# Attention scores of two images at once, in 32x32 pieces of the array, with a new order at the end of an eight-core vision kernel

## The chip, the cores and the metric

One Trainium2 chip, all eight NeuronCores, each with the same program and its own share of the queries and outputs. The metric is device microseconds of the slowest core. A core has TensorE (PE; its weight loads are listed as PEld), VectorE (DVE), ScalarE (ACT), GpSimd (POOL) and SyncE (SP), each with its own in-order list of instructions. They meet only through semaphores.

## The reference

16 images of 256x256 go through three parts: a wavelet stage with learned weights, causal attention with 16 heads of 16 features over the 256 rows of an image, and a gated recurrence over the 16 images, whose state is a 256x256 array.

```python
h = tok(x, ...)                                   # Haar split, weighted bands, merge
z = layernorm(h)
q, k, v = (einsum('oi,bsi->bso', W, z) for W in (Wq, Wk, Wv))
score = where(causal, einsum('bhnd,bhmd->bhnm', q, k) / 4, -inf)
h = h + einsum('oi,bsi->bso', Wo, softmax(score) @ v)
z = layernorm(h)
for xt in z:                                      # one step an image
    f, i = sigmoid(xt @ wf.T + c @ uf.T + bf), sigmoid(xt @ wi.T + c @ ui.T + bi)
    c = f * c + i * tanh(xt @ wc.T + c @ uc.T + bc)
h = h + tanh(z @ wo.T + c @ uo.T + bo)
```

## The kernel before

Every core computes the wavelet stage, K and V of all images. It owns 32 of the 256 queries of each image, and with them 32 rows of the output and 32 rows of the state.

**Steps.** The work is a software pipeline written out by hand. Step s issues, on every engine, parts of several images: for TensorE (`pe_program`, L135) Z of image s+2, K and V of image s+1 (L1185), transposes T of the probabilities of image s-1 (L1347), transposes TX of image s+2 (L1257), the scores of image s (S, L1332), wavelet rows Y of later images (up to step 9), and the products of the probabilities with V of image s-1 (PV, L1350). The other engines' loops (L528, L733, L1127) follow the same step number. From step 15 on, `drains(s)` hands over to shorter lists (`drain`, L691 and L1090).

**Attention.** 32 queries of 16 heads are 512 rows. A "unit" of 128 rows by 384 columns (the first 128 queries' half against 128 tokens, the second against 256) is one PSUM bank; an image has two, m = 0 and 1, eight heads each. `spread_q` (L924) writes the queries of eight heads along a block diagonal of 128x128, so that one product over all 128 features gives the scores of eight heads. Four matmuls an image (L1339, L1340). VectorE adds the mask and takes the row maximum (L968) and negates it (L972). ScalarE takes the exponential (L627) and normalises (L635), TensorE transposes, ScalarE copies (L600), and PV writes 32x32 blocks of which half are wanted. `take_attention` (L945) picks these with three instructions an image (L951, L957).

**Groups.** Images go through the output projection, residual, layer norm and gate products in groups, `BACK_GROUPS` (L42): images 0-3, 4-7, 8-10, 11-12, 13-15. A group that ends with image e gets WO and `add_attention` (L986, with L992 to L1001) in step e+2; its layer norm goes through GpSimd (L515) and ScalarE (L657); TX2 and the gate products FI, G and X come in step e+3, with `take_gates` on ScalarE (L665) or `take_last_gates` on VectorE (L1032).

**Scans.** The recurrence takes one image after another. `SCANS_AT` (L57) says in which step. A scan is 96 small bf16 products (SMALL, L1286 to L1289), two adds on VectorE (L1028, L1030), a tanh (L684), and the new state in three bf16 parts (`next_state`, L1054). Scans 12 to 15 sum in PSUM instead (PUT_X and STATE, L1300 to L1323), which drops the adds.

**What orders the work.** Each engine's list, nothing else: `xt_lo` (L983) frees TX for K of the next image, and stands on VectorE behind the row maxima of its step. The staging banks of PSUM go round in the order of the program (five of them, `stage_place`, L198). SyncE's and GpSimd's lists follow the same groups.

## Time and profile before

| | |
|---|---|
| median of 3 runs | 246.48 us (246.01 to 246.50) |
| the profiled execution | 246.07 us, span of its slowest core (core 0) 244.3 us |
| spans of the cores | 240.8 to 244.3 us |
| busy: TensorE, VectorE, ScalarE, GpSimd | 209.9, 192.7, 151.5, 117.8 us |
| weight loads of TensorE | 179.7 us |
| instructions | 7112 |

The span runs from the first to the last instruction of a core; what lies around it is 1.8 us here. Each row of a timeline is one instruction, or several of the same kind. A float32 matmul appears as two records. TensorE's records overlap, since matmuls are pipelined, so their lengths don't add up; the distance from one start to the next is the cost. "idle before" names the engine that released the wait.

### The profile page before, as it was taken

How to read it: one execution, taken by the hardware profiler on the slowest of the kernel's cores; microseconds unless marked ns; L12 is line 12 of the kernel's file. 1: busy time of each engine (PE TensorE's matmuls, PEld its weight loads, DVE VectorE, ACT ScalarE, POOL GpSimd, SP SyncE). 2: the span in 40 equal slices, each digit the busy share in tenths (PEclk: the TensorE clock that was granted, in tenths of full speed). 3: DMA queues.
4: the chain of work that ended last, by engine and by line, in shares of the span. 5: the costliest groups of instructions: out<-in, count | busy, mean ns of one | idle time of the engine just before them, and what ended most of it. 6: DMA issues, size and time to landing. Idle time of an engine off the chain costs nothing.

```text
span 244.2 us, 7112 instructions; the slowest of 8 cores (240.8 to 244.3 us)
## 1 busy us (share of the span) xinstructions
PE 209.9 (86%) x2480; PEld 179.7 (74%) x2480; DVE 192.7 (79%) x977; ACT 151.5 (62%) x493; POOL 117.8 (48%) x263
## 2 busy tenths in 40 slices
PE   8482777995998999799899999989999999888980
PEld 7241555873985886679798888989898999777870
DVE  1789884698999989989889999995686669854435
ACT  0151355765777995888689585968859566841012
POOL 0399019192939679988263843606744306001002
PEclk9999586798899999999999999999999999999996
DMA  6999910000000000000000000000000000000002
GB/s 147 319 298 327 363 42 15 1 7 0 8 0 9 4 6 5 1 8 7 3 7 3 8 4 7 5 3 8 4 5 4 8 3 0 4 3 3 3 3 86
DMA packets 4386, 10.62 MB, mean 43 GB/s; under 512 B 1408, under 2 KB 2688, under 8 KB 4096
## 3 DMA queue, kind: packets, MB, share of 16 engines
q1 hardware_dynamic: 3488, 9.80, 12.1%
q10 hardware_dynamic: 864, 0.37, 0.9%
q8 instruction: 20, 0.33, 0.6%
q14 instruction: 14, 0.11, 0.2%
HBM read 9.12 MB, written 0.52 MB: 39 GB/s over the span
## 4 chain that ended last, share of the span: by engine, by line
DVE 38%; PE 35%; ACT 11%; POOL 6%; issue 5%; DMA 3%; DVEq 0%; POOLq 0%
PE stage L1185 14%; DVE dot_junk L834 12%; ACT probs L627 5%; DVE scores L968 3%; DMA map_raw<-maps_in_d 3%; DVE q_diag L927 3%; PE small L1320 2%; PE scores L1340 2%; PE stage L1249 2%; PE stage L1201 2%; PE stage L1347 2%; PE small L1185 1%; PE small L1286 1%; POOL yh L456 1%; ACT yh L566 1%
## 5 line engine op out<-in xcount | busy, mean ns | idle before, releaser
L834 DVE CUSTOM_DVE_ANT_1 dot_junk<-yh,wmap 128x128 f32<-128x128 f32 (+1 forms) x144 | 46.1, 383 | 0.7 <-ACT yh L566 0.7
L627 ACT ACTIVATE probs<-scores,neg_max 128x128 f32<-128x128 f32 x64 | 26.4, 417 | 25.6 <-DVE neg_max L972 25.4
L467 POOL TENSOR_SCALAR var<-var 128x2 f32<-128x2 f32 x16 | 4.5, 278 | 63.5 <-ACT square_junk L609 63.4
L456 POOL TENSOR_SCALAR yh<-yh,band_s 128x64 f32<-128x64 f32 (+2 forms) x48 | 32.9, 702 | 0.0
L635 ACT ACTIVATE probs<-probs,row_inv_sum 128x128 f32<-128x128 f32 x64 | 23.9, 460 | 0.1
L1185 PE MATMUL stage<-xt_hi,wh_hi 128*128 128x256 f32 x64 | 20.4, 319 | 4.0 <-DVE xt_lo L983 4.0
L968 DVE CUSTOM_DVE_ANT_0 scores<-scores,const 128x128 f32<-128x128 f32 x64 | 21.7, 379 | 1.4 <-PE scores L1340 1.2
L1185 PE MATMUL stage<-wh_hi,xt_hi 128*128 128x256 f32 x64 | 19.3, 302 | 0.0
L1340 PE MATMUL scores<-k_t,q_diag 128*128 128x256 f32 x64 | 19.1, 380 | 0.0
L1185 PE MATMUL stage<-xt_lo,wh_hi 128*128 128x256 f32 x64 | 19.1, 298 | 0.0
L1185 PE MATMUL stage<-xt_hi,wh_lo 128*128 128x256 f32 x64 | 19.0, 297 | 0.0
L1201 PE MATMUL stage<-y,const 128*128 128x512 f32 x32 | 17.6, 639 | 1.2 <-DVE y L411 1.2
L1249 PE MATMUL stage<-yh,const 128*128 128x512 f32 x32 | 17.6, 637 | 1.2 <-ACT x_gate L677 1.2
L1185 PE MATMUL stage<-wh_hi,xt_lo 128*128 128x256 f32 x64 | 18.6, 290 | 0.0
L1185 PEld LDWEIGHTS stage<-xt_hi,wh_hi 128*128 128x128 f32 x64 | 13.1, 205 | 7.4 <-issue 3.9
L1185 PE MATMUL stage<-wh_lo,xt_hi 128*128 128x256 f32 x64 | 18.5, 288 | 0.0
L1286 PE MATMUL small<-c_parts,u_parts 128*128 128x64 bf16 x144 | 16.6, 190 | 0.9 <-issue 0.9
L1287 PE MATMUL small<-c_parts,u_parts 128*128 128x64 bf16 x144 | 16.6, 190 | 0.0
L1288 PE MATMUL small<-c_parts,u_parts 128*128 128x32 bf16 x144 | 16.5, 178 | 0.0
L1289 PE MATMUL small<-c_parts,u_parts 128*128 128x32 bf16 x144 | 16.4, 176 | 0.0
L517 POOL TENSOR_TENSOR ln<-ln,neg_half 128x1 f32<-128x1 f32 x5 | 3.0, 601 | 27.7 <-DVE ln L1001 27.7
L1286 PEld LDWEIGHTS small<-c_parts,u_parts 128*128 128x128 bf16 x144 | 13.8, 96 | 2.7 <-issue 2.6
(176 smaller groups left out, 736.8 us busy)
## 6 DMA issues: line engine op xcount, KB each, us to landing
xin<-x_in_d SPq DMA_DIRECT2D x8, 512.0 KB, 18.5
w_rest<-rest_in_d SPq DMA_DIRECT2D x1, 1280.0 KB, 17.3
w_ffn<-ffn_in_d SPq DMA_DIRECT2D x1, 1024.0 KB, 22.9
map_raw<-maps_in_d SPq DMA_DIRECT2D x1, 768.0 KB, 7.1
qkv_raw<-qkv_in_d SPq DMA_DIRECT2D x1, 768.0 KB, 11.6
const<-consts_in_d SPq DMA_DIRECT2D x1, 605.0 KB, 10.7
own<-xs SPq DMA_DIRECT2D x32, 16.1 KB, 1.8
out<-h SPq DMA_DIRECT2D x2, 128.0 KB, 1.8
```

The source lines that it names most:

```text
L456: last = pool.tensor_scalar(yh[:, at, :, first:end], yh[:, at, :, first:end], band_s[:, n, b:b + 1], None, ALU.mult)
L627: act.activation(probs[:, n % 2, m, first:end], scores[:, m, first:end], ACT.Exp, bias=neg_max[:, j:j + 1], accum_out=row_sum[:, j:j + 1]) ...
L635: act.activation(probs[:, n % 2, m, first:end], probs[:, n % 2, m, first:end], ACT.Copy, scale=row_inv_sum[:, j:j + 1]).then_inc(probs_rea ...
L834: dve.tensor_tensor_reduce(junk, yh[:, at, :, first:end], weights, 1.0, 0.0, ALU.mult, ALU.add, level_dots[:, n, 0:1] if col == 9 else dot ...
L968: last = dve.tensor_tensor_reduce(at, at, causal[:, first:end], 1.0, LOWEST, ALU.add, ALU.max, row_max[:, 2 * m + part:2 * m + part + 1])
L1185: last = pe.matmul(dst, lhs, rhs, start=(n == 0), stop=(n == len(terms) - 1))
L1201: pe.matmul(bank("Y", n), row_fwd, y[:, n % Y_RING].rearrange("p i c -> p (i c)"), start=True, stop=True)\
L1249: pe.matmul(bank("Z", n), row_inv, yh[:, at].rearrange("p i c -> p (i c)"), start=True, stop=True)\
L1286: pe.matmul(both, u_parts[:, 0, w, k, cols], two, start=(k == 0), stop=False)
L1287: pe.matmul(both, u_parts[:, 1, w, k, cols], two, start=False, stop=False)
L1288: pe.matmul(main, u_parts[:, 0, w, k, cols], c_parts[:, k, 2, :], start=False, stop=False)
L1340: pe.matmul(scores[:, m, P:SC_W], q_diag[:, n % 2, m, 1, :], k_t[:, n % 2, m, :], start=True, stop=True)\
```

## The change

**Scores by pieces.** A unit is now four heads of two images, still 128 rows. Unit n belongs to images 2(n//2) and 2(n//2)+1. Its 128 rows are four column pieces of the array (two halves of the features, two images), its two row pieces are two groups of 32 features (two heads each). Each matmul has 32 rows and 32 columns of weights; 16 of them a unit where an image had four. The spread queries shrink to 256 elements a pair and are written by one instruction.

**PV and heads by pairs.** PV of a pair runs in one go in every second step, with the same number of matmuls; `take_attention` handles a pair with three instructions. V gets a fourth buffer, K a third.

**Sign.** The query mask holds -1/4, the causal mask +1e30; VectorE takes the row minimum, which is the negated maximum, and the exponential has scale -1. L972 is gone.

**Groups and end.** Groups of 4, 4, 4, 2, 2. Scan 8 alone is in step 14, behind its scores; group 2's FI and G come in step 14 ahead of the transposes of unit 13. Everything behind step 14 is a list of its own on every engine; scans 9 and 10 keep the old form, 11 to 15 sum in PSUM, in the two banks of the scores, in turn. VectorE normalises unit 15 and takes the gates of groups 3 and 4.

```diff
-BACK_GROUPS = ((0, 4), (4, 4), (8, 3), (11, 2), (13, 3))
+BACK_GROUPS = ((0, 4), (4, 4), (8, 4), (12, 2), (14, 2))
-V_RING = 3
+V_RING = 4
+K_RING = 3
+HEAD_PAIRS = P // (2 * DH)
+QUADRANT = 2 * OWN_T
-SCANS_AT = {7: (0,), 8: (1,), 9: (2,), 10: (3,), 11: (4,), 12: (5, 6), 13: (7,), 14: (8, 9),
-            **{s: (s - 5,) for s in range(15, 21)}}
+SCANS_AT = {7: (0,), 8: (1,), 9: (2,), 10: (3,), 11: (4,), 12: (5, 6), 13: (7,), 14: (None, 8), 15: (9, 10)}
+EARLY_GATES_AT = 14
+FIRST_IN_PSUM = 11
+def pair_at(s):
+    return s // 2 - 1 if s >= 2 and s % 2 == 0 else None
 def pe_program():
...
         if to_gate is not None:
             jobs += [("TX2", to_gate)]
+        if s == EARLY_GATES_AT:
+            jobs += [("FI", to_gate), ("G", to_gate)]
         if attends(s - 1):
-            jobs += [("T0", s - 1), ("T1", s - 1)]
+            jobs += turned(s - 1)
...
-        if to_gate is not None:
+        if s == EARLY_GATES_AT:
+            jobs += [("X", to_gate)]
+        elif to_gate is not None:
             jobs += [("FI", to_gate), ("G", to_gate), ("X", to_gate)]
...
-        if attends(s - 1):
-            jobs += [("PV", s - 1)]
+        if pair_at(s) is not None:
+            jobs += [("PV", pair_at(s))]
+    jobs += [("WO", 3), ("SMALL", (15, 0)), ("S", 15)] + turned(14) + [("TX2", 3), ("SMALL", (15, 1))] + turned(15)
+    jobs += [("FI", 3), ("G", 3), ("PV", 7), ("X", 3), ("PUT_X", 11), ("STATE", 11), ("WO", 4), ("PUT_X", 12),
+             ("STATE", 12), ("TX2", 4), ("FI", 4), ("G", 4), ("PUT_X", 13), ("STATE", 13), ("PUT_X", 14), ("STATE", 14),
+             ("X", 4), ("PUT_X", 15), ("WARM", WARM_AFTER_LAST), ("STATE", 15)]
...
                 act.wait_ge(max_ready, 2 * n + m + 1)
-                    act.activation(probs[:, n % 2, m, first:end], scores[:, m, first:end], ACT.Exp,
+                    act.activation(probs[:, n % 2, m, first:end], scores[:, m, first:end], ACT.Exp, scale=-1.0,
...
+            normalise(14, 0)
+            normalise(14, 1)
+            exps(15, 0)
+            exps(15, 1)
+            gate_tanh(9)
+            take_probs_t(14)
+            apply_ln2(3)
+            take_xt2(3)
+            gate_tanh(10)
+            take_probs_t(15)
+            last_gate_tanh(11)
+            apply_ln2(4)
+            last_gate_tanh(12)
+            take_xt2(4)
+            for n in (13, 14, 15):
+                last_gate_tanh(n)
...
-            def spread_q(n):
-                for m in range(KT):
-                    last = dve.tensor_tensor(
-                        q_diag[:, n % 2, m].rearrange("p i (h q) -> p i h q", h=HPT),
...
+            def spread_q():
+                dve.tensor_tensor(
+                    q_diag[:, :, :, :].rearrange("p c i (h q) -> p (c i) h q", h=2),
+                    q_ps.rearrange("p m n (i q) -> p (m n i) q", i=TILES).unsqueeze(2).to_broadcast([P, 8, 2, OWN_T]),
+                    head_mask.unsqueeze(1).unsqueeze(3).to_broadcast([P, 8, 2, OWN_T]), ALU.mult).then_inc(q_ready, 1)
...
-                        last = dve.tensor_tensor_reduce(at, at, causal[:, first:end], 1.0, LOWEST, ALU.add, ALU.max,
-                                                        row_max[:, 2 * m + part:2 * m + part + 1])
-                    last.then_inc(max_step, 1)
-                    dve.wait_ge(max_step, 2 * n + m + 1)
-                    dve.tensor_scalar(neg_max[:, 2 * m:2 * m + 2], row_max[:, 2 * m:2 * m + 2], -1.0, None, ALU.mult)\
-                        .then_inc(max_ready, 1)
+                        last = dve.tensor_tensor_reduce(at, at, causal[:, first:end], 1.0, HIGHEST, ALU.add, ALU.min,
+                                                        neg_max[:, 2 * m + part:2 * m + part + 1])
+                    last.then_inc(max_ready, 1)
...
+            row_maxima(15)
+            add_attention(3)
+            take_small(15, 0)
+            invert_sums(15)
+            normalise(15, 0)
+            normalise(15, 1)
+            next_state(9)
+            take_small(15, 1)
+            take_last_gates(3)
+            next_state(10)
+            take_attention(7)
+            keep_x(3)
+            next_state(11)
+            add_attention(4)
+            next_state(12)
+            take_last_gates(4)
+            for n in (13, 14):
+                next_state(n)
+            keep_x(4)
+            next_state(15)
...
             def job_s(n):
-                taken(pe, "K", n)
-                pe.wait_ge(q_ready, n + 1)
-                for m in range(KT):
-                    if n:
-
-                        pe.wait_ge(exp_done, 4 * (n - 1) + 2 * (m + 1))
-                    pe.matmul(scores[:, m, 0:P], q_diag[:, n % 2, m, 0, :], k_t[:, n % 2, m, 0:P], start=True, stop=True)
-                    pe.matmul(scores[:, m, P:SC_W], q_diag[:, n % 2, m, 1, :], k_t[:, n % 2, m, :], start=True, stop=True)\
-                        .then_inc(s_full, 1)
+                first_image = n - n % 2
+                taken(pe, "K", first_image + 1)
+                pe.wait_ge(q_ready, n // 2 + 1)
+                if n:
+
+                    pe.wait_ge(exp_done, 4 * n)
+                for i, (first, end) in enumerate(((0, P), (P, SC_W))):
+                    for m in range(KT):
+                        for image in range(2):
+                            for half in range(2):
+                                r, c = 2 * (n % 2) + half, 2 * m + image
+                                rows = slice(32 * r, 32 * r + 32)
+                                last = pe.matmul(scores[32 * c:32 * c + 32, half, first:end], q_diag[rows, c, i, :],
+                                                 k_t[rows, (first_image + image) % K_RING, m, 0:end - first],
+                                                 start=True, stop=True)
+                last.then_inc(s_full, 2)
```

## Rows read from the trace of the kernel before

**Rows 1.** Busy time of each engine by stretch: stretch, length, then engine (instructions), clock, DMA.

```profile
52.16:127.26 75.10, 66.90 (x637) 55.69 (x636) 70.24 (x374) 57.30 (x192) 53.43 (x113) 0.98 0.02 5
127.26:190.92 63.66, 62.68 (x874) 55.72 (x873) 52.51 (x281) 49.86 (x168) 31.88 (x76) 1.00 0.02 5
190.92:203.03 12.11, 12.11 (x160) 11.48 (x159) 8.92 (x42) 6.78 (x24) 0.70 (x2) 1.00 0.01 3
203.03:244.27 41.24, 31.04 (x647) 27.83 (x645) 23.69 (x110) 15.56 (x53) 6.35 (x15) 0.95 0.05 15
...
92.94:104.70 11.76, 9.57 (x87) 7.29 (x86) 11.31 (x61) 8.19 (x29) 11.06 (x24) 1.00 0.01 4
```

**Rows 2.** Groups of instructions by line and shape: busy us, mean ns, idle before.

```profile
L927 DVE TENSOR_TENSOR q_diag<-small,const 128x256 f32<-128x256 f32 x32 | 11.3, 415 | 2.2 <-PE small L1185 2.2
...
L972 DVE TENSOR_SCALAR neg_max<-row_max 128x2 f32<-128x2 f32 x32 | 7.0, 220 | 1.1
...
L957 DVE SCALAR_TENSOR_TENSOR attn_t<-stage,const,low_part 128x32 f32<-128x32 f32 x32 | 6.6, 246 | 0.6
...
L951 DVE TENSOR_SCALAR low_part<-stage,const 128x64 f32<-128x64 f32 x16 | 4.4, 278 | 1.8 <-PE stage L1361 1.4
...
L1185 PE MATMUL small<-x_own,wh_q 128*128 128x64 f32 x64 | 8.3, 273 | 0.0
```

**Rows 3.** Timeline of TensorE, steps 10 and 11: start, length, what, count.

```profile
162.91 0.30 PE L1230 MATMUL stage<-level_dots,ones 128*128 128x24 f32 x2
163.21 0.34 PE L1360 MATMUL stage<-probs_t,v 128*32 128x64 f32 x8
...
170.88 0.39 PE L1339 MATMUL scores<-k_t,q_diag 128*128 128x128 f32 x2
171.11 0.60 PE L1340 MATMUL scores<-k_t,q_diag 128*128 128x256 f32 x2
...
172.20 0.28 PE L1239 MATMUL stage<-y_mean,const 128*128 128x4 f32 x2
172.41 0.34 PE L1360 MATMUL stage<-probs_t,v 128*32 128x64 f32 x8
...
172.93 1.12 PE L1249 MATMUL stage<-yh,const 128*128 128x512 f32 x2
```

**Rows 4.** Timeline of VectorE behind the scores of step 13.

```profile
190.75 0.36 DVE L1028 TENSOR_TENSOR pre<-small,x_gate 128x192 f32<-128x192 f32 x1 [3.42 <-PE small L1289]
...
193.25 0.29 DVE L968 CUSTOM_DVE_ANT_0 scores<-scores,const 128x128 f32<-128x128 f32 x1
...
194.94 0.69 DVE L983 TENSOR_TENSOR xt_lo<-stage,xt_hi 128x512 fp32r<-128x512 f32 x1
```

**Rows 5.** Chain that ended last: products of one K and one V.

```profile
167.02 2.93 PE stage L1185 x24
```

**Rows 6.** Timelines of TensorE and VectorE behind the scores of step 14.

```profile
204.45 0.19 PE L1286 MATMUL small<-c_parts,u_parts 128*128 128x64 bf16 x1
...
205.73 0.18 PE L1289 MATMUL small<-c_parts,u_parts 128*128 128x32 bf16 x1
...
220.04 0.48 DVE L992 SCALAR_TENSOR_TENSOR h<-h,own,stage 96x256 f32<-96x256 f32 x1
...
224.06 2.89 PE L1185 MATMUL stage<-xt,w_ffn 128*128 128x96 f32 x24 [0.51 <-issue]
...
227.84 1.96 PE L1320 MATMUL small<-c_parts,u_parts 128*128 128x32 bf16 x72
...
233.95 1.97 PE L1320 MATMUL small<-c_parts,u_parts 128*128 128x32 bf16 x72
```

**Rows 7.** Timeline of TensorE, then busy times and clock of the stretch after.

```profile
56.77 0.37 PE L1230 MATMUL stage<-level_dots,ones 128*128 128x24 f32 x2 [2.17 <-DVE level_dots L882]
...
59.43 0.55 PE L1185 MATMUL stage<-xt_hi,wh_hi 128*128 128x256 f32 x1 [1.34 <-DVE xt_lo L983]
...
58.00:64.00 6.00, 4.66 (x27) 4.60 (x27) 5.49 (x34) 5.54 (x21) 2.79 (x6) 0.72 0.00 0
```

More of the change, by code:

```diff
@@ L132, in smalls_before, with turned @@
     return sum(has_small(t, k) for t in range(FIRST_STEP, s + 1) for k in range(2) if (t, k) < (s, turn))
+def turned(unit):
+    return [("T0", unit), ("T1", unit)]
 def pe_program():
@@ L307, in build @@
         stage = ps("stage", [P, STAGE_BANKS, 512])
-        scores = ps("scores", [P, KT, 512])
+        scores = ps("scores", [P, 2, 512])
         small = ps("small", [P, 512])
@@ L734, in _ @@
                 to_add, to_gate = group_ending(BACK_GROUPS, s - 2), group_ending(BACK_GROUPS, s - 3)
-                if drains(s):
-                    drain(s, to_add, to_gate)
-                    continue
                 if attends(s + 2) and s + 2 >= FIRST_Z:
@@ L978, in invert_sums, with normalise @@
                     dve.reciprocal(row_inv_sum[:, 2 * m:2 * m + 2], row_sum[:, 2 * m:2 * m + 2]).then_inc(inv_ready, 1)
+            def normalise(n, m):
+                dve.wait_ge(inv_ready, 2 * n + m + 1)
+                for part, (first, end) in enumerate(((0, P), (P, SC_W))):
+                    j = 2 * m + part
+                    dve.tensor_scalar(probs[:, n % 2, m, first:end], probs[:, n % 2, m, first:end],
+                                      row_inv_sum[:, j:j + 1], None, ALU.mult).then_inc(probs_ready, 1)
             def take_xt_lo(n):
@@ L1127, in _ @@
             for s in range(FIRST_STEP, LAST_STEP + 1):
-                if drains(s):
-                    drain(s)
-                    continue
                 if has_small(s, 0) and not queries_alone(s):
@@ L1180, in keep_warm @@
                 for _ in range(count):
-                    pe.matmul(scores[:, 0, 0:P], ones[:, :], ones[:, :], start=True, stop=True)
+                    pe.matmul(small[:, 0:P], ones[:, :], ones[:, :], start=True, stop=True)
             def product(dst, terms):
@@ L1457, in core_constants @@
     query = CORES * (p % OWN_T) + core
-    diag = np.where(token[None, :] <= query[:, None], 0.0, MASKED)
+    diag = np.where(token[None, :] <= query[:, None], 0.0, -MASKED)
     parts["causal"] = np.concatenate([diag, np.zeros((P, P)), diag], axis=1)
```

199 lines of the change are left out of this document (68 added, 131 removed).

## The prediction

> **What bounds the kernel now.** I read the page first, then the busy times by stretch, then the costs of the instructions that change, then the order of time around the end. The page's shares of busy time are means over parts that differ, so I cut the span where the first weight load of a step's scores starts (step 0 at 52.16, step 7 at 127.26, step 13 at 190.92, step 14 at 203.03) [rows 1]. From step 0 to 7 VectorE is busy 70.2 of 75.1 us and TensorE 66.9: VectorE's stretch, with TensorE close behind. From 7 to 13 TensorE is busy 62.7 of 63.7 and VectorE 52.5: TensorE's stretch. From 13 to 14 TensorE is never free. From step 14 to the end (41.2 us) no engine is full: a chain of scans, layer norm and gates sets the time. So the change has to be priced four times.
>
> **VectorE's savings.** The query spread goes from four instructions a pair of images to one of the same 256 elements: 24 of 32 go, at 11.3/32 = 0.35 us net [rows 2], 1.05 a pair. The 32 negations (L972) go: 0.22 each, 0.44 an image. Taking the heads costs (4.4 + 6.6)/16 = 0.69 an image now [rows 2]; a pair at twice the width I put at 0.95, by bounds of 0.69 (width free) and 1.38 (cost per element), so 0.43 a pair. Together some 1.15 an image. The minimum in place of the maximum at L968, and the scale of -1 in the exponential, replace an operand of the same instruction; no row shows them, I take 0, with up to 0.1 us an image either way in the range.
>
> **TensorE's savings.** Scores of an image take 172.20 - 170.88 = 1.3 us [rows 3]: two records for each matmul, 0.23 us for the two of 128 columns (171.11 - 170.88), so 0.43 for the two of 256. A unit of the change has 16 matmuls, 32 records, two of 128 and two of 256 columns on each of eight pieces of the array. If the eight run side by side, a unit takes what one piece takes: 2 x 0.11 + 2 x 0.215 = 0.65. If only the four column pieces do, 1.3. The nearest rows are the products with V (L1360, L1361), four column pieces: 32 records in 0.52 us (172.41 to 172.93), 16 ns a record, where a record lasts some 0.22 (eight that start 16 ns apart span 0.34) [rows 3]. So column pieces do run together. Nothing shows two row pieces; I take 0.65 since the two halves write different banks and the records come 16 ns apart. The array pays for the change of shape: L1230's last record ends at 163.21 and the first narrow one starts at 163.21 [rows 3], where wide ones follow each other 0.11 apart. I put 0.27 on a round trip (0.16 in, 0.11 out), bounds 0 and 0.5. So a unit is 0.9, saves 0.4. The products with V keep their number, but pay one round trip a pair instead of two: 1.33 for 2 x 0.8, saves 0.27 a pair.
>
> The Trainium skill says the same of the drain (TensorEngine Tiling (Array Packing), Key Properties: changing the tiling mode drains the engine), and it speaks against this change, which adds 16 such round trips. Without that rule the unit would be 0.65 and the stretches below some 4 us shorter; the trace agrees with the rule.
>
> **Steps 0 to 7.** VectorE loses about 7.6 us here, and 1 us of query spread ahead of step 0. Not all comes through. By pairs of steps TensorE has some 16 to 17.5 us of work left, and GpSimd is busy 11.06 of 11.76 us in step 4 to 5 [rows 1], which no saving of VectorE shortens. I take -1.0 ahead of step 0 and -4.7 here (-2.5, -1.0, -1.1 and -0.1 for steps 0-2, 2-4, 4-6, 6-7). Bounds: 0 and -8.6. **-5.7**.
>
> **Steps 7 to 13.** By TensorE: six score units at -0.4, three pairs at -0.27, TX2 of group 2 moved behind step 13 (-0.2). **-3.4**; bounds +1.5 (four pieces at once) and -6.
>
> **Step 13 to 14.** Here moves hurt. Group 2 now ends with image 11, so its layer norm comes a step later, and its gate products now stand ahead of the transposes and scores of step 14. Before, TensorE filled the time behind the scores of step 13 with gates, X and V products. Now it has only the queries (8.3/8 = 1.0 [rows 2]), then waits for K of image 15, which wants xt_lo, which stands on VectorE behind: the inputs of scan 7, the residual and norm of group 2 (L992 to L1001, some 1.4 us, newly in front; the first of them is 0.48 [rows 6]), tanh and state 7 (adds and state now 190.75 to 193.25), and the row maxima (to 194.94) [rows 4]. xt_lo starts 4.0 us after the scores now; 4.0 + 1.4 - 0.35 + 0.7 for itself ends at 5.7. TensorE is idle from 1.9 to 5.7. Then K and V 2.9 (24 records [rows 5]), transpose of group 2 0.4, its copy on ScalarE behind that of V (0.9 idle), 24 gate records 2.7, T 0.65: scores of step 14 at 13.4 instead of 12.1. **+1.3**; bounds -1 and +2.5.
>
> **Step 14 to the end.** I walk the new lists by hand, zero at the scores of 14. Only scan 8 follows them (before, scan 8 was already done), and 11 to 15 go through PSUM (one more than now). Units: a scan of the old form is 1.6 of TensorE (204.45 to 205.91 and its start [rows 6]) and 2.7 of adds, tanh and state [rows 4]; one in PSUM 3.06 (227.84 to 233.95 is two [rows 6]). Scan 8: 1.0 to 2.6; X 3.45; V products of pair 6 to 4.8; VectorE takes maxima of 14, sums, X, the heads at 5.8 and only then state 8: 7.25. Scan 9 7.3 to 8.9, scores of 15 to 9.8, T of 14 to 10.4. Then TensorE waits for the transpose of group 3, which needs VectorE's maxima of 15 (to 11.45), the norm (12.85), GpSimd, and ScalarE behind exponentials, tanh 9 and the copies of T: 15.55. VectorE also takes on the normalisation of 15 (four instructions; nearest rows L957 and L951 [rows 2], 0.2 to 0.4 each; 1.0 in all) ahead of state 9: 16.4. Scan 10 16.5 to 18.1, T 15, gates of group 3 to 21.4, gates taken 22.0, state 10 23.4; scan 11 24.0 to 25.9; scan 12 27.05 to 29. The residual of group 4 waits for state 11: 27.8, norm 29.25, xn 30.8, gates 31.85 to 34.75 (now from the residual to the first gate record 220.04 to 224.06, and 2.89 for the gates [rows 6]). Scan 13 stands behind them: 34.95, 14 and 15 3.06 later each, the last ends at 43.0. From there to the end 8.35 as now (235.92 to 244.27 [rows 1, 6]). 51.4 for 41.2: **+10.2**; bounds +5 and +13.
>
> **The clock.** The idle spells of 3.8 us (step 13) and 5.1 us (10.4 to 15.55) are new. Now the clock is full (1.00) from 127 to 203 [rows 1], where TensorE's idle time adds up to 1.0 us. Earlier TensorE stood 2.17 us and, two instructions later, 1.34 us, and the stretch behind, 58 to 64, was granted 0.72 [rows 7]: part of it at 1.2 instead of 2.4 GHz, 6 x 0.28 = 1.7 us of work lost. I add one such loss, **+1.7**; bounds 0 and +5.
>
> **Sum.** 244.3 - 5.7 - 3.4 + 1.3 + 10.2 + 1.7 = 248.4 us span; the profiled execution took 246.07 for a span of 244.3, so +1.8: **250.2 us**. It lies 0.4 below the median of 246.48, which I leave to the range.
>
> **Rivals.** (A) Faster: VectorE was the only bound up to step 10. TensorE's "busy" contains waits inside modelled ends, so all the relief comes through: -8.6 to step 7, 2.6 more in steps 7 to 10 (three steps at 1.4 of VectorE where I count 0.5), and the clock holds. 244.3 - 8.6 - 6.0 + 1.3 + 10.2 + 1.8 = 243.0. It decides once scores of step 13 start over 11.5 us earlier, before 179.4. For it: VectorE's 94% up to step 7. Against: TensorE's 89% right behind. Chance 0.20. (B) The two row pieces take turns, and the change doesn't do what it says: a unit is 1.55, 0.64 more than I count; seven steps bound by TensorE 4.5, half of it in the first seven 2.2, the last two 1.3: 258.2. Chance 0.10. (C) The gains reach 10 to 12 us and the end gives them back: 246.1 to 246.5, no change. Chance 0.05. The forecast, by steps as above, with its own range 247.5 to 255: 0.65. The range takes in A's upper part and leaves B out: 243.5 to 255. Faster by over 0.2% (0.5 us, about what a measurement can tell here) 0.20, within 0.05, slower 0.75.
>
> **What would show it.** In the new trace: a scores unit of 0.9 us whose 256-column records start under 60 ns apart (B: over 100); scores of step 7 near 121.6 and of step 13 near 182; an idle spell of 3 to 4 us ahead of K behind the scores of step 13, ended by xt_lo; one of about 5 us ahead of the group transpose L1375, ended by xn; 51 to 53 us from the scores of step 14 to the end; a granted clock under 1.00 between steps 13 and 15. It is wrong if the walk of the end is too long: should the last stretch be under 47 us (41.2 + 5.7 + 3.4 - 1.3 - 1.7 = 47.3), the change is faster.

## The result and the profile after

Before: 246.49 us median of 4 runs (246.01 to 247.07), taken beside the new ones. After: 257.69 us median of 4 (255.65 to 259.54). The ratio is 1.0426, 95% interval 1.0359 to 1.0493: 10.5 us slower by the ratio (8.8 to 12.2), 11.2 by the medians. Some executions of a kernel are slow as a whole, with a lower granted clock on some cores; ratios leave them out and medians don't, and the profiled execution here is marked as one (259.54 us, the longest of the four). Its cores span 249.2 to 257.8 us. I read core 1, the slowest. Cores 2, 3, 5 and 7 have its stretches within 0.8 us each; cores 0, 4 and 6 differ (step 0 to 4 in 35.1 to 35.5 us, 5 to 7 in 23.1 to 23.7, 13 to 14 in 14.9). Core 1 is the slowest because it reaches step 0 last, at 55.2 us.

Busy times by stretch, cut as in [rows 1] at the first weight load of the scores of steps 0, 4, 5, 7, 13 and 14 (columns as in [rows 1]; the last but two is the granted clock; the last row is step 0 to 7 together):

```profile
55.20:92.43 37.23, 32.23 (x369) 23.94 (x368) 33.50 (x187) 30.67 (x104) 27.06 (x57) 1.00 0.02 5
92.43:105.54 13.11, 9.75 (x142) 7.63 (x141) 10.99 (x56) 9.12 (x30) 12.41 (x27) 0.91 0.03 7
105.54:130.09 24.55, 24.55 (x296) 19.70 (x295) 16.56 (x90) 17.03 (x58) 14.67 (x31) 0.84 0.02 5
130.09:190.35 60.26, 59.92 (x1015) 50.33 (x1014) 44.54 (x247) 48.84 (x166) 28.17 (x65) 1.00 0.02 6
190.35:204.49 14.14, 10.33 (x98) 9.39 (x97) 5.19 (x27) 7.34 (x25) 4.09 (x11) 0.88 0.01 2
204.49:257.75 53.26, 37.08 (x799) 32.68 (x798) 25.81 (x117) 13.43 (x45) 6.68 (x15) 0.83 0.04 12
55.20:130.09 74.89, 66.53 (x804) 51.26 (x803) 61.05 (x331) 56.81 (x191) 54.14 (x113) 0.93 0.02 6
```

The same cuts of before, where [rows 1] has no row of its own:

```profile
52.16:92.94 40.78, 35.56 (x306) 29.22 (x305) 38.63 (x211) 31.32 (x105) 27.32 (x58) 0.96 0.02 5
104.70:127.26 22.56, 21.77 (x249) 19.19 (x248) 20.30 (x105) 17.80 (x62) 15.05 (x33) 1.00 0.03 7
```

| stretch | before | after | change | forecast |
|---|---|---|---|---|
| step 0 to 4 | 40.78 | 37.23 | -3.5 | -3.5 |
| 4 to 7 | 34.32 | 37.66 | +3.3 | -1.2 |
| 7 to 13 | 63.66 | 60.26 | -3.4 | -3.4 |
| 13 to 14 | 12.11 | 14.14 | +2.0 | +1.3 |
| 14 to end | 41.24 | 53.26 | +12.0 | +10.2 |

The clock's +1.7 stood apart in the forecast; measured, it sits inside the rows. Ahead of step 0 the two cores shown differ by +3.0 (forecast -1.0), but over all cores step 0 starts at 48.9 to 55.2 us after, and at 49.4 to 52.2 before, so that the first part is mostly the spread between cores (mean 50.6 before, 51.3 after, 49.7 in run 1 below). VectorE did get lighter up to step 7 (61.1 us for 70.2), and the time there is the same. In four stretches the granted clock is under 1.00, where before it was 1.00 in three of them and 0.95 at the end.

TensorE's timeline at the places that matter (start, length, what, idle before and its releaser). First a unit of scores in step 11, to be read beside [rows 3], then the three longest idle spells:

```profile
171.35 0.88 PE L1330 MATMUL scores<-k_t,q_diag 32*32 32x128 f32 x32
172.16 0.39 PE L1223 MATMUL stage<-y_mean,const 128*128 128x4 f32 x2
...
100.00 0.49 PE L1339 MATMUL stage<-const,probs 128*128 128x128 f32 x3
103.86 0.90 PE L1339 MATMUL stage<-const,probs 128*128 128x128 f32 x3 [3.36 <-ACT xs L622]
...
195.34 0.53 PE L1169 MATMUL stage<-xt_hi,wh_hi 128*128 128x256 f32 x1 [2.41 <-DVE xt_lo L975]
...
218.36 0.66 PE L1372 MATMUL stage<-const,xn 128*128 128x128 f32 x2 [4.33 <-ACT xn L661]
```

The unit is 0.81 us from start to start where it was 1.32, so the pieces do what they say. The second row group is new and was not forecast: where TensorE's list is at step 5 (the scores that end the stretch 4 to 5 come behind it), between the two halves of the transposes of unit 4, TensorE stands 3.36 us and waits for ScalarE's `xs`, which frees the next staging bank. The others are the forecast idle ahead of K of image 15 (2.41) and that ahead of the transpose of group 3 (4.33).

What ScalarE waits for in step 5 is GpSimd's root of the variance. GpSimd's timeline:

```profile
98.45 0.61 POOL L410 TENSOR_TENSOR haar_lo<-xin 128x256 f32<-128x256 f32 x1
...
101.23 0.34 POOL L412 TENSOR_TENSOR y<-haar_lo 128x64 f32<-128x64 f32 x1
...
102.09 0.84 POOL L470 TENSOR_TENSOR rstd<-var,neg_half 128x2 f32<-128x2 f32 x1
```

It goes without a pause from 89.5 to there: bands of image 4, the own features of group 0, and then Haar of image 13 (98.45 to 101.57), which nobody needs for several steps. Only behind that come the variance and its root (102.09), for which ScalarE waits, and TensorE behind it.

### The profile page after: what moved, and what is told of

Read it like the earlier page. It is cut to its first block, busy times and chain, and to the rows that moved or that the text cites. A ratio compares the mean times of both kernels' runs of the same rounds, so it can differ in the third digit from the quotient of the medians.

```text
span 257.8 us, 7825 instructions; the slowest of 8 cores (249.2 to 257.8 us)
## 1 busy us (share of the span) xinstructions
PE 215.1 (83%) x2882; PEld 175.1 (68%) x2882; DVE 173.8 (67%) x901; ACT 148.5 (58%) x483; POOL 118.5 (46%) x263
## 4 chain that ended last, share of the span: by engine, by line
PE 43%; DVE 27%; ACT 12%; POOL 7%; issue 5%; DMA 4%; DVEq 0%; POOLq 0%
PE stage L1169 18%; DVE dot_junk L827 8%; ACT probs L631 5%; DMA map_raw<-maps_in_d 4%; PE stage L1185 3%; PE scores L1305 3%; PE scores L1330 3%; PE stage L1233 3%; DVE scores L955 3%; PE stage L1339 2%; POOL rstd L470 2%; ACT xs L622 2%; PE stage L1241 2%; ACT square_junk L613 1%; PE small L1169 1%
## 5 line engine op out<-in xcount | busy, mean ns | idle before, releaser
L827 DVE CUSTOM_DVE_ANT_1 dot_junk<-yh,wmap 128x128 f32<-128x128 f32 (+1 forms) x144 | 45.2, 377 | 2.9 <-ACT yh L570 2.9
L468 POOL TENSOR_SCALAR var<-var 128x2 f32<-128x2 f32 x16 | 4.4, 273 | 61.2 <-ACT square_junk L613 61.1
L955 DVE CUSTOM_DVE_ANT_0 scores<-scores,const 128x128 f32<-128x128 f32 x64 | 20.9, 387 | 17.2 <-PE scores L1330 17.2
L1169 PE MATMUL stage<-xt_hi,wh_hi 128*128 128x256 f32 x64 | 21.3, 333 | 5.9 <-DVE xt_lo L975 5.7
L639 ACT ACTIVATE probs<-probs,row_inv_sum 128x128 f32<-128x128 f32 (+1 forms) x60 | 22.6, 470 | 0.0
L1185 PE MATMUL stage<-y,const 128*128 128x512 f32 x32 | 21.3, 759 | 0.5 <-DVE y L412 0.5
L1169 PEld LDWEIGHTS stage<-xt_hi,wh_hi 128*128 128x128 f32 x64 | 13.4, 209 | 8.2 <-issue 8.2
L1339 PE MATMUL stage<-const,probs 128*128 128x128 f32 x96 | 14.9, 288 | 3.6 <-ACT xs L622 3.4
L1169 PEld LDWEIGHTS stage<-xt,w_ffn 128*128 128x128 f32 x120 | 15.5, 210 | 2.6 <-issue 2.6
L1169 PE MATMUL stage<-xt,w_ffn 128*128 128x128 f32 (+1 forms) x120 | 16.0, 295 | 1.3 <-issue 1.3
L1270 PE MATMUL small<-c_parts,u_parts 128*128 128x64 bf16 x132 | 15.8, 192 | 0.7 <-issue 0.7
L622 ACT ACTIVATE xs<-stage,rstd 128x256 f32<-128x256 f32 x32 | 13.5, 477 | 4.7 <-POOL rstd L470 4.4
L1271 PE MATMUL small<-c_parts,u_parts 128*128 128x64 bf16 x132 | 15.9, 195 | 0.0
```

What stands on the lines that cost most here:

```text
L622: last = act.activation(xs[:, at, i, 0:D], bank("Z", n)[:, i * D:(i + 1) * D], ACT.Copy, scale=rstd[:, at, i:i + 1])
L639: act.activation(probs[:, n % 2, m, first:end], probs[:, n % 2, m, first:end], ACT.Copy, scale=row_inv_sum[:, j:j + 1]).then_inc(probs_rea ...
L827: dve.tensor_tensor_reduce(junk, yh[:, at, :, first:end], weights, 1.0, 0.0, ALU.mult, ALU.add, level_dots[:, n, 0:1] if col == 9 else dot ...
L955: last = dve.tensor_tensor_reduce(at, at, causal[:, first:end], 1.0, HIGHEST, ALU.add, ALU.min, neg_max[:, 2 * m + part:2 * m + part + 1])
L1169: last = pe.matmul(dst, lhs, rhs, start=(n == 0), stop=(n == len(terms) - 1))
L1185: pe.matmul(bank("Y", n), row_fwd, y[:, n % Y_RING].rearrange("p i c -> p (i c)"), start=True, stop=True)\
```

## The experiments

My theory after the result: three separate losses. GpSimd's queue in step 4 holds TensorE up (a). TensorE's idle spells bring the low clock with them, which slows what follows (b). The later groups lengthen the end (c). The rival: the pieces themselves, by their changes of the array's shape, eat what they save. Ratios are to the kernel before on the same chip (246.0 to 246.2 us), with 95% intervals; the changed kernel's is 1.0426. A microsecond gained or lost in the time as a whole is worked out from ratios.

**1. Dummy work in the idle spells.**

```diff
-            jobs += turned(s - 1)
+            jobs += turned(s - 1)[:1] + [("WARM_SCORES", 12)] * (s == 5) + turned(s - 1)[1:]
+        if s == 14:
+            jobs += [("WARM_IN", ("K", 15, 14))]
-    ... + turned(14) + [("TX2", 3), ...
+    ... + turned(14) + [("WARM_IN", ("TX2", 3, 16)), ("TX2", 3), ...
-             ("STATE", 12), ("TX2", 4), ...
+             ("STATE", 12), ("WARM_IN", ("TX2", 4, 6)), ("TX2", 4), ...
```

> The changed kernel with 46 matmuls of 128 columns more, which compute nothing that is used: 12 into the bank of the scores in the idle spell of step 5, 12 into K's bank ahead of K of image 15 in step 14, 16 and 6 into TX2's bank ahead of the group transposes 3 and 4. No data path changes. Theory (the clock): the changed kernel has low-clock stretches of about 7 + 3.4 to 7 + 7 + 7 us behind its four new idle spells, some 25 us at half speed, of which perhaps a third comes through to the end, as VectorE and the chain cover the rest: 3 to 8 us less than the changed kernel (about 249 to 253 for 256), and the granted clock is 1.00 behind each filled spell. Rival (the chain of other engines sets the pace, the clock costs nothing): 0.5 us less to 1 us more, and the stretches from the scores of step 7 to 13 and of 14 to the end keep their 60.3 and 53.3 us.

Ratio 1.0113 (1.0004 to 1.0222), from two executions of 247.41 and 249.94 us; the median of all four is 251.15. The added matmuls (48, where my expectation says 46) take 3.1% off, 7.7 us of 246.2. Busy times by stretch, from step 4 on (core 4), and a row of its timeline:

```profile
87.79:100.28 12.49, 11.80 (x165) 9.73 (x164) 10.98 (x56) 8.51 (x29) 11.79 (x26) 1.00 0.02 5
100.28:121.66 21.38, 21.17 (x295) 17.43 (x294) 15.41 (x90) 17.34 (x60) 14.61 (x32) 1.00 0.03 7
121.66:181.96 60.30, 59.92 (x1015) 50.33 (x1014) 44.57 (x247) 48.90 (x166) 28.21 (x65) 1.00 0.02 6
181.96:195.03 13.07, 11.68 (x125) 10.85 (x124) 5.18 (x27) 7.27 (x25) 4.10 (x11) 1.00 0.01 2
195.03:245.60 50.57, 38.48 (x843) 34.21 (x842) 25.83 (x117) 13.44 (x45) 6.69 (x15) 0.93 0.04 13
...
95.69 2.84 PE L1402 MATMUL scores<-ones 128*128 128x128 f32 x24
```

Where the clock was low, time is given back: 0.6, 3.2, 1.1 and 2.7 us, 7.6 together; where it was full (7 to 13), nothing changes. The waits themselves stay: 12.49 is still more than before's 11.76. The last stretch is not at full clock even so (0.93 here, 0.87 to 0.97 over the cores), where I expected 1.00 behind each filled spell. So (b) is shown, and the part of its price that filling gives back is 7.6 us. It is dearest where TensorE's work is the pace behind the spell: in 105.54:130.09 of the changed kernel TensorE is busy 24.55 of 24.55 us, in the last stretch 37.08 of 53.26. The Trainium skill (TensorE: Matmul & The Clock Gate, HAM oscillation — how this bites in real kernels) describes this pattern, an engine that waits between bursts and then starts each burst at the low clock; here the runs agree, with 7.6 us for four such spells. Run 10 below shows the clock's price with nothing else changed.

**2. Haar of images 13 to 15 a step later.**

```diff
-HAARS_AT = {..., 0: (8, 9), **{s: (s + 9,) for s in range(1, 7)}}
+HAARS_AT = {..., 0: (8, 9), **{s: (s + 9,) for s in range(1, 4)}, **{s: (s + 8,) for s in range(5, 8)}}
```

> The changed kernel with GpSimd's Haar work of images 13, 14 and 15 done in steps 5, 6 and 7, and none in step 4. Theory (the idle spell of step 5 is GpSimd's backlog from step 4: bands, own features and Haar, so that the reciprocal root of the norm comes late): the spell of 3.4 us ahead of the transposes in step 5 shrinks to under 1 us, the clock stays full there, and step 4 to 7 takes 35 us in place of 37.7; the time is 2 to 3 us less than the changed kernel's. Rival (the spell is owed to the new order of VectorE and ScalarE, GpSimd is only named): the spell stays at over 2.5 us and the time is within 0.7 us of the changed kernel's. A third: Haar later brings Y and K of images 13 to 15 late, and steps 6 to 8 give it back.

252.61 us, ratio 1.0286 (1.0225 to 1.0348). By stretch from step 4 to 13, and GpSimd's timeline in step 4 (core 2):

```profile
88.76:97.99 9.23, 9.13 (x141) 7.01 (x140) 8.71 (x52) 8.51 (x29) 8.53 (x19) 1.00 0.02 5
97.99:119.54 21.55, 21.18 (x296) 17.43 (x295) 16.64 (x95) 17.32 (x60) 15.01 (x34) 1.00 0.03 8
119.54:180.96 61.42, 60.16 (x1015) 50.25 (x1014) 45.70 (x247) 48.70 (x166) 30.51 (x71) 1.00 0.02 6
...
94.23 0.59 POOL L513 TENSOR_SCALAR h<-h,own 128x256 f32<-128x256 f32 x1
94.91 0.22 POOL L468 TENSOR_SCALAR var<-var 128x2 f32<-128x2 f32 x1
```

The variance follows straight on the own features, TensorE is busy 9.13 of 9.23 us, and step 4 to 7 falls from 37.66 to 30.78, more than I expected (35): the spell went, and the low clock behind it. 7 to 13 gave back 1.2 (on every core), 13 to 14 another 0.8 on this core, at a clock of 0.77 for 0.88. Of the time as a whole 3.4 us are gained, where I expected 2 to 3. So (a) is shown.

**3. Another order of the end.**

```diff
-    jobs += [("WO", 3), ("SMALL", (15, 0)), ("S", 15)] + turned(14) + [("TX2", 3), ("SMALL", (15, 1))] + turned(15)
-    jobs += [("FI", 3), ("G", 3), ("PV", 7), ("X", 3), ("PUT_X", 11), ...
+    jobs += [("WO", 3), ("SMALL", (15, 0)), ("S", 15), ("TX2", 3)] + turned(14) + [("FI", 3), ("G", 3), ("X", 3)]
+    jobs += [("SMALL", (15, 1))] + turned(15) + [("PV", 7), ("PUT_X", 11), ...
```

with `add_attention(3)` ahead of `row_maxima(15)` on VectorE and `apply_ln2(3)`, `take_xt2(3)` ahead of the exponentials of 15 on ScalarE; `next_state(9)` and `take_last_gates(3)` also move up on VectorE.

> The changed kernel with another order of the end alone, the same instructions: the group transpose 3 goes ahead of the transposes of image 14, the gates of group 3 and X ahead of those of image 15; VectorE takes the residual and norm of group 3 ahead of the minima of image 15; ScalarE takes the norm 3 and its copy ahead of the exponentials of 15. Theory (the end is a chain of norm, gates and scans, and group 3 waits behind scores it doesn't need): the spell of 4.3 us ahead of the transpose of group 3 goes, scans 9 to 12 come earlier, and the last stretch takes 47 to 49 us in place of 53.3: 4 to 6 us less in all. Rival (the last 30 us are set by the row scores 15 to products with V to group 4, which this order delays): the same or up to 2 us more.

251.46 us, ratio 1.0224 (1.0174 to 1.0274). The last stretch, and the transpose of group 3 (core 2):

```profile
201.59:249.83 48.24, 34.84 (x799) 30.70 (x798) 26.18 (x117) 13.32 (x45) 6.50 (x15) 0.90 0.04 13
...
211.06 0.41 PE L1372 MATMUL stage<-const,xn 128*128 128x128 f32 x2 [0.72 <-ACT xn L661]
```

4.33 us of idle time became 0.72, and the stretch is 5.0 us shorter on this core. Over the cores it takes 48.2 to 50.7 us, where I expected 47 to 49, for 53.2 to 54.1 in the changed kernel: 4.1 by the means. Part of that is clock (0.90 for 0.83 on this core). The time as a whole is 5.0 us less. The list of the end in the change had put group 3 behind scores that it doesn't need.

**4. Groups and end without the pieces.** Scores, query spread, PV and heads by one image as before, in the changed kernel's groups, sign and order (the rings of V and K are back at 3 and 2):

```diff
-        if pair_at(s) is not None:
-            jobs += [("PV", pair_at(s))]
+        if attends(s - 1):
+            jobs += [("PV", s - 1)]
-                                last = pe.matmul(scores[32 * c:32 * c + 32, half, first:end], q_diag[rows, c, i, :], ...
+                    pe.matmul(scores[:, m, 0:P], q_diag[:, n % 2, m, 0, :], k_t[:, n % K_RING, m, 0:P], ...
```

> The changed kernel's groups (4, 4, 4, 2, 2), its order of the end and its turned sign, but scores, query spread and products with V by one image again, as before the change: the pieces of 32 by 32 for the scores are undone alone. Theory (the pieces save time, the groups and the end lose it): 4 to 8 us slower than the changed kernel, some 260 to 264; the stretch from step 7 to 13 back at 63 to 64 us, the last stretch still 51 to 54. Rival (mode changes and the pieces' own waits cost the time): faster than the changed kernel, 250 to 254.

256.56 us, ratio 1.0426 (1.0374 to 1.0479), that of the changed kernel. Both expectations missed. By stretch (core 0, from step 0 to the end; the cuts stand 0.22 us later than elsewhere, behind the first weight load, so that the last stretch is 53.1 us by the others' cut):

```profile
52.35:91.78 39.43, 35.57 (x307) 29.37 (x305) 36.53 (x203) 31.23 (x106) 27.67 (x58) 0.96 0.02 5
91.78:103.20 11.42, 9.61 (x87) 7.29 (x86) 10.69 (x58) 7.86 (x27) 10.72 (x24) 1.00 0.01 2
103.20:125.44 22.24, 21.77 (x249) 19.19 (x247) 19.06 (x103) 17.76 (x61) 15.63 (x33) 1.00 0.02 7
125.44:187.67 62.23, 62.08 (x872) 55.50 (x871) 48.67 (x264) 48.71 (x165) 27.98 (x65) 1.00 0.02 6
187.67:201.69 14.02, 11.19 (x107) 10.45 (x106) 6.68 (x33) 7.36 (x25) 4.09 (x11) 0.88 0.00 1
201.69:254.57 52.88, 37.38 (x719) 33.67 (x717) 26.33 (x120) 13.51 (x45) 6.68 (x15) 0.86 0.04 12
```

The pieces gain 2.2 us in step 0 to 4 and 2.0 in 7 to 13, and lose 4.0 in 4 to 7 (37.66 for 33.66), where they run into GpSimd and the clock. Their sum is nil. The end is as long without them, so its +12 is owed to the groups, the lists of the end and the clock: (c) is shown for these together, not for the groups alone.

**5. The sign alone,** on the kernel before (the causal mask and the exponential's scale are turned with it):

```diff
-                        last = dve.tensor_tensor_reduce(at, at, causal[:, first:end], 1.0, LOWEST, ALU.add, ALU.max, ...
-                    dve.tensor_scalar(neg_max[:, 2 * m:2 * m + 2], row_max[:, 2 * m:2 * m + 2], -1.0, None, ALU.mult)
+                        last = dve.tensor_tensor_reduce(at, at, causal[:, first:end], 1.0, HIGHEST, ALU.add, ALU.min, ...
-    parts["head_mask"] = (p[:, None] // DH == np.arange(HPT)) * DH ** -0.5
+    parts["head_mask"] = (p[:, None] // DH == np.arange(HPT)) * -(DH ** -0.5)
```

> The kernel before with the sign of the scores turned alone: the 32 negations L972 go, everything else stays. The prediction priced them at 0.44 us an image on VectorE. Theory (VectorE sets the pace up to step 7, with TensorE close behind; TensorE from 7 to 13; the end has two such negations on its chain at most): steps 0 to 7 shorter by 1 to 3.1 us (7 images at 0.44, less what TensorE holds back), 7 to 13 the same within 0.3, the end the same within 0.7: 1 to 3.5 us less than the kernel before, some 243 to 245 for 246.2. Rival (the negations lie beside other work everywhere): within 0.5 us of the kernel before.

243.02 us, ratio 0.9870 (0.9810 to 0.9929). By stretch (core 1):

```profile
53.32:92.79 39.47, 35.41 (x307) 29.33 (x305) 36.51 (x203) 31.46 (x105) 27.60 (x58) 0.96 0.02 5
92.79:104.21 11.42, 9.62 (x86) 7.30 (x85) 10.72 (x59) 7.89 (x28) 10.72 (x24) 1.00 0.01 2
104.21:126.46 22.25, 21.76 (x249) 19.17 (x247) 19.08 (x101) 17.82 (x61) 15.60 (x33) 1.00 0.02 7
126.46:189.00 62.54, 62.31 (x875) 55.72 (x874) 49.83 (x269) 49.79 (x168) 31.84 (x75) 1.00 0.02 6
201.12:242.14 41.02, 31.01 (x647) 27.84 (x645) 22.84 (x106) 15.71 (x53) 6.35 (x15) 0.95 0.05 15
```

Step 0 to 7 is 2.0 us shorter, as expected. 7 to 13 is 1.1 shorter, where I expected nothing: TensorE's busy time there fell by 0.37 only, so the rest was TensorE's idle time, 0.98 us before [rows 1] and 0.23 now. Against run 4, which has this sign too, the groups and the lists of the end, with the clock, cost 14.0 + 53.1 in place of 12.1 [rows 1; this stretch kept its length] + 41.0, 14.0 us; in the medians 13.5.

**6 to 8. Both orders; with dummy work; with `xt_lo` first.** Run 6 joins the edits of 2 and 3. Run 7 adds dummy matmuls:

```diff
+            jobs += [("WARM_IN", ("K", 15, 14))]
+    ("WARM_IN", ("WO", 3, 4)) ahead of ("WO", 3), ("WARM_IN", ("PV", 7, 6)) ahead of ("PV", 7),
+    ("WARM_IN", ("TX2", 4, 7)) ahead of ("TX2", 4), ("WARM_IN", ("CU", 0, 5)) ahead of ("CU", 0)
```

Run 8 is run 7 without those of K, and with this on VectorE:

```diff
+                if s == 13:
+                    take_xt_lo(s + 2)
                 if group_ending(BACK_GROUPS, s - 2) is not None:
                     add_attention(group_ending(BACK_GROUPS, s - 2))
```

> The two reorderings of the runs so far together, Haar of images 13 to 15 a step later and the other order of the end; the groups, pieces and sign of the change stay, no dummy work. If the two losses are separate and add up: steps 4 to 7 in some 31 us (37.6 in the changed kernel), the last stretch 49 to 50 (53.3), 9 to 10 us less than the changed kernel: about 247, level with the kernel before. If both only took back the same thing (the clock over the whole span), the gain is that of one alone: 251 to 252.

> The kernel with both reorderings and dummy matmuls of 128 columns ahead of five operations that wait: 14 ahead of K of image 15, 4 ahead of the output product of group 3, 6 ahead of the last product with V, 7 ahead of the group transpose 4, 5 ahead of the last product. Theory (what is left over the kernel before is low clock behind the idle spells of 2.4, 1.3 and 1.7 us): the clock stays full from step 7 on, 13 to 14 takes 13.1 us (14.1 to 14.9 without), the last stretch 46.5 to 48 (49 to 50 without): 2.5 to 4 us less than the same kernel without them, about 243.5, faster than the kernel before. Rival (the chain of scans doesn't run on TensorE's clock): within 1 us of the kernel without them.

> As the kernel with both reorderings and the dummy matmuls, but in step 13 VectorE takes the low part of image 15's transpose (L975) ahead of the residual and norm of group 2, state 7 and the minima, and the 14 dummy matmuls ahead of K of image 15 are left out. Theory (as predicted, K of image 15 waits only for that low part): the idle spell of 2.4 us ahead of K goes, step 13 to 14 takes 11.0 to 12.0 us in place of 13.1 and what follows keeps its length: 1 to 2 us less than with them. Rival (K then waits for something else, or the later minima bring transposes and scores of step 14 late by as much): within 0.5 us.

Run 6: 248.84 us, ratio 1.0097 (1.0064 to 1.0129). Run 7: 243.53, 0.9887 (0.9830 to 0.9945). Run 8: 247.32, 1.0036 (1.0003 to 1.0069). Steps 13 to 14 and 14 to the end of run 6 (core 7) and of run 7 (core 7):

```profile
183.06:198.00 14.94, 11.31 (x98) 10.24 (x97) 5.19 (x27) 7.34 (x25) 4.10 (x11) 0.77 0.01 2
198.00:247.87 49.87, 36.50 (x799) 32.37 (x798) 26.18 (x117) 13.33 (x45) 6.49 (x15) 0.87 0.04 13
```

```profile
181.93:195.02 13.09, 11.70 (x126) 10.86 (x125) 5.19 (x27) 7.27 (x25) 4.09 (x11) 1.00 0.01 2
195.02:241.76 46.74, 38.24 (x843) 34.26 (x842) 26.18 (x117) 13.32 (x45) 6.49 (x15) 0.98 0.05 14
```

The two orders add up: 3.4 and 5.0 us alone, 8.1 together (my 247 was near 2 us too low). The dummy work gives another 5 us at an unchanged list of real work, so that the changed kernel's design is now 1.1% ahead of the kernel before. What is left of the loss behind step 13 in run 7, 13.09 + 46.74 for 12.1 + 41.0 in run 5, is 6.7 us; no run separates what of it is the groups and what the scans and lists of the end. Run 8 (core 3) refutes my reading of step 13:

```profile
183.65:199.09 15.44, 10.53 (x97) 9.44 (x97) 5.42 (x27) 7.14 (x25) 4.09 (x11) 0.89 0.01 2
...
191.41 0.41 PE L1374 MATMUL stage<-const,xn 128*128 128x128 f32 x2 [2.13 <-ACT xn L661]
193.97 1.41 PE L1171 MATMUL stage<-xt,w_ffn 128*128 128x128 f32 x5 [2.16 <-issue]
```

K no longer waits, but the transpose of group 2 and its gate products do, 2.13 and 2.16 us: TensorE comes to them sooner, and their norm now stands on VectorE behind `xt_lo`. The step takes 15.44 for 13.09 (16.3 to 16.7 on six of the eight cores, at 0.79). The trace separates the 2.35 us. The gate products start 10.32 us behind the scores (9.58 in run 7), so the waits alone make the step 0.7 us longer, not shorter. Their 24 records take the other 1.6, at the low clock: 4.37 us from the first gate record to the first transpose (193.97 to 198.34) for 2.76 in run 7. K's wait was the first of two that end close together, not the only one.

**9. Haar later on the kernel before with the sign turned** (the edit of 2 on run 5).

> The kernel before with the sign turned, and GpSimd's Haar work of images 13, 14 and 15 done in steps 5, 6 and 7. Theory (step 4 is GpSimd's in every version, as its 11.06 busy us of 11.76 in the kernel before say): step 4 to 5 falls from 11.4 to about 9.5 us here too, 5 to 7 stays at 22.2, later Haar costs up to 1 us in 7 to 13: 1 to 2 us less than with the sign alone, about 241.5 for a before of 246. Rival (only the pieces, which run ahead of GpSimd, meet that backlog): step 4 to 5 stays over 11 us and the time is that of the sign alone, 243.

242.53 us, ratio 0.9845 (0.9781 to 0.9909): not to be told from run 5. Step 4 to 5 (core 7); 7 to 13 took 62.89, 0.35 more than in run 5:

```profile
90.60:100.98 10.38, 9.63 (x87) 7.31 (x86) 9.69 (x55) 7.76 (x28) 8.17 (x18) 1.00 0.01 2
```

GpSimd's backlog costs 1.0 us here and 3.9 with the pieces (13.11 to 9.23), and 3.0 more in 5 to 7 (24.55 to 21.55), for TensorE comes there earlier and its clock falls too. With Haar later in both, 4 to 7 takes 30.78 us with the pieces and 32.69 here: the pieces gain 1.9 us where they seemed to lose 4.0.

**10 and 11. What a unit and a change of shape cost.**

```diff
-                for i, (first, end) in enumerate(((0, P), (P, SC_W))):
+                for i, (first, end) in [(0, (0, P)), (1, (P, SC_W))] * 2:
```

```diff
                 for i, (first, end) in enumerate(((0, P), (P, SC_W))):
+                    if i:
+                        pe.matmul(scores[:, 0, P:2 * P], ones[:, :], ones[:, :], start=True, stop=True)
```

> The changed kernel with each unit's 32 matmuls of the scores made twice in a row, so that 32 more run in the same shape of the array, 16 times. It prices the pieces themselves. By the prediction's term (0.65 us for eight pieces side by side) step 7 to 13 grows from 60.3 by 6 x 0.65 = 3.9 us; if the two row pieces of a column took turns, by 6 x 1.3 = 7.8. If VectorE sets the pace there with its 0.65 hidden, by less than 1.

> The changed kernel with one full-size matmul of 128 columns between the first and the second half of each unit of scores, so that the array changes shape twice more, 16 times. It prices the change of shape. By the prediction's terms (0.27 a round trip and 0.11 for the matmul) step 7 to 13 grows from 60.3 by 6 x 0.38 = 2.3 us; if changing shape costs nothing, by 0.7; if it drains everything before (a record's whole 0.2 to 0.3 us both ways), by 6 x 0.6 = 3.6.

269.20 us (1.0949) and 266.34 us (1.0832). Run 10, steps 5 to 7 on core 5, the same and 7 to 13 on core 2:

```profile
96.14:118.71 22.57, 22.56 (x359) 18.61 (x359) 15.25 (x90) 17.20 (x60) 14.49 (x32) 1.00 0.02 7
102.32:129.33 27.01, 27.01 (x360) 21.92 (x359) 16.67 (x90) 17.56 (x60) 15.32 (x32) 0.81 0.02 6
129.33:193.08 63.75, 63.64 (x1208) 53.89 (x1207) 44.94 (x247) 49.24 (x166) 28.26 (x65) 1.00 0.02 6
```

Run 11, 7 to 13 on core 6, and a unit on core 5:

```profile
126.25:189.34 63.09, 62.94 (x1027) 51.91 (x1026) 44.85 (x247) 49.19 (x166) 28.38 (x65) 1.00 0.02 6
...
172.22 0.45 PE L1332 MATMUL scores<-k_t,q_diag 32*32 32x128 f32 x16
172.60 0.49 PE L1326 MATMUL scores<-ones 128*128 128x128 f32 x2
173.02 0.66 PE L1332 MATMUL scores<-k_t,q_diag 32*32 32x256 f32 x16
173.61 0.27 PE L1223 MATMUL stage<-y_mean,const 128*128 128x4 f32 x1
```

**The unit.** The stretch grows by (63.75 - 60.26)/6 = 0.58 us for 16 matmuls (32 records) without a change of shape; forecast 0.65, and 1.3 if the row pieces took turns. By the starts of the records themselves the second half of a doubled unit costs 0.70 us: the scores take 4.86 us of the stretch in the changed kernel, from their starts to the next ones, and 9.06 in run 10, on every core. The stretch shows less because some 0.6 us of small waits elsewhere in it (transposes of probabilities, products with V; core 2) go away. In run 11 sixteen records of 256 columns start within 0.59 us, 37 ns apart.

**The change of shape.** The stretch grows by (63.09 - 60.26)/6 = 0.47, less the added matmul. My expectation put that at 0.11, but it is two records: 24 such records took 2.84 us in run 1, so 0.24. That leaves 0.23 by the stretch; by the timeline, 172.22 to 173.61 is 1.39, less 0.81 and 0.24: 0.34. The prediction had 0.27. The Trainium skill's rule is that a change of mode drains the engine (TensorEngine Tiling (Array Packing), Key Properties); that a change isn't free is borne out at this price, and what of it is the drain no run separates.

**The clock, once more.** All eight cores of run 10 run one program, and TensorE stands 2.4 us in step 5 on cores 2, 3 and 5 alike. On cores 3 and 5 the clock stays at 1.00 and step 5 to 7 takes 22.57 us; on core 2 it is 0.81, and 27.01. This is the clock's price with nothing else changed, 4.4 us, and it shows that such a spell doesn't bring the low clock each time. The whole times of runs 10 and 11 grow by 12.9 and 10.0 us, more than 16 units at 0.70 and 0.58 us (11.2 and 9.3), and most of all on cores where the last stretch takes over 60 us at 0.73 to 0.74, while on others it takes 54 to 56 at 0.80 to 0.84.

**12. Haar of 14 and 15 both in step 6** (run 7 otherwise):

```diff
+HAARS_AT = {..., **{s: (s + 9,) for s in range(1, 4)}, 5: (13,), 6: (14, 15)}
```

> The kernel with both reorderings and the dummy matmuls, but Haar of image 13 in step 5 and of images 14 and 15 in step 6 (they were in 5, 6 and 7). Theory (the 1.1 us that step 7 to 13 took more with Haar later, 61.4 for 60.3, is an idle spell of 0.65 us in step 7 ahead of the means of image 15): that stretch is back at 60.3 to 60.6, the steps 5 to 7 take up to 0.5 more: 0.5 to 1 us less than with Haar in step 7, about 242.8 for a before of 246. Rival: two Haars in step 6 hold up the norm's root there and the gain is gone: 243.5 or more.

242.30 us, ratio 0.9832 (0.9747 to 0.9917). By stretch, steps 5 to 7 and 7 to 13 (core 5):

```profile
99.90:121.45 21.55, 21.17 (x295) 17.43 (x294) 16.65 (x95) 17.31 (x60) 17.35 (x39) 1.00 0.03 8
121.45:181.73 60.28, 59.92 (x1015) 50.33 (x1014) 44.56 (x247) 48.83 (x166) 28.18 (x65) 1.00 0.02 6
```

The 1.2 us came back and cost nothing in step 6. The ratio is the lowest here, some 15 us below the changed kernel, with all its parts kept. Its interval overlaps those of runs 5, 7 and 9, so which of the four is fastest stays open.

## Why the prediction was wrong

The direction was right, slower with 0.75, and the time outside the range: 257.69 for 250.2, high end 255.0. The step that failed is the clock: a term of 1.7 us that measured 7.6, which is 5.9 of the 7.5 us by which the forecast missed. Behind it stands a wait in step 5 that the prediction didn't have.

**Ahead of step 0: open.** The -1.0 forecast there is smaller than the spread between cores and executions.

**Steps 0 to 4, right:** -3.5 (-3.8 by the means of the cores), by VectorE's relief as said.

**Steps 4 to 7, the step that failed first.** The prediction had seen GpSimd busy 11.06 of 11.76 us [rows 1] and drew from it that the saving is smaller there. It did not ask what stands behind GpSimd's queue if TensorE arrives earlier: a spell of 3.36 us in a place where before TensorE never stood long, and the low clock behind it. With the clock full this part is -0.45 (33.87 in run 1 for 34.32), under half of the forecast -1.2; with the clock it is +3.3, and with GpSimd's queue mended -3.5 (30.78 in run 2).

**The clock, the term mis-sized most.** It was put at one loss of 1.7 us, taken from [rows 7], with a bound of 5. Measured: filling the spells gives back 7.6 us, in four stretches. The two idle spells that the prediction itself had worked out (steps 13 and 14) should have had a loss each, and the one in step 5 was missed. The price of one is also larger, 3.2 us in step 5 to 7, since all of TensorE's work behind it sets the pace there. Range and term should have been worked out spell by spell.

**Steps 7 to 13, the right sum by two errors.** -3.4 was to be all TensorE's. By runs 4 and 5 it is -1.1 for the sign (forecast nothing here, since VectorE was thought free), -0.3 for the groups (-0.2), and -2.0 for the pieces (-3.2). The unit itself is right: 0.81 from its start to the next operation, and the last transpose ahead of it takes 0.20 to the unit's start where it took 0.11, so 0.90, forecast 0.9. Six units gain 2.4 us as forecast. The traces of run 4 and of the changed kernel show where the rest of the -3.2 went, by the distances from one start to the next, summed over the stretch. The products with V gained 0.25 us (3.24 to 2.99) for the forecast 0.8: their round trips were priced too high. The transposes of probabilities take 0.36 more (3.95 to 4.31), as waits, and the first wavelet product behind a unit 0.1 more each time, 0.3 in all; why, no run shows.

**Step 13 to 14.** Forecast 13.4; 13.07 with the clock full, 14.14 without. The spell ahead of K was 2.41 us for 3.8. Half of the difference is that `xt_lo` was done sooner (K starts 5.0 us behind the scores, forecast 5.7), half that TensorE came to it later (at 2.6, forecast 1.9), as it waited 0.62 us for ScalarE ahead of the queries. That K's wait alone was in the way is refuted by run 8.

**Step 14 to the end, right in kind.** The walk gave 51.4; 50.57 with the idle spells filled, 53.26 as it is. The idle ahead of group 3's transpose was 4.33 us for 5.1, ended by xn as said.

**Rivals.** B (row pieces take turns) falls by run 10: 0.58 to 0.70 a unit, not 1.3. It gave 258.2, next to the result, by a mechanism that isn't there: that closeness is luck, and the time alone would have seemed to prove it. A (all the relief comes through, 243.0) is near what the design reaches once its two orders are mended and the clock is kept, 243.5 and 242.3 in runs 7 and 12, but by other terms: in run 12 step 0 to 7 takes 68.02 us, 7.1 less than before where A had 8.6; 7 to 13 takes 3.4 less for A's 6.0; and the end 5.6 more for A's 10.2. As a forecast of this change it was wrong. C (the gains cover the end) didn't come.
